# A spline stage on 8 cores: its four-lane chunks filled from the image tile in SBUF instead of from a copy in HBM

### What does this kernel compute?

```python
def _gn(v, G=16, eps=1e-5):
    g = v.reshape(B_, H_, W_, G, C_ // G)
    m = jnp.mean(g, axis=(1, 2, 4), keepdims=True)
    s = jnp.var(g, axis=(1, 2, 4), keepdims=True)
    return ((g - m) / jnp.sqrt(s + eps)).reshape(v.shape)

def _L0_conv_ref(x, grid, W):
    bases = _spline_bases(x, grid, SPLINE_ORDER)      # 8 cubic basis functions of each element
    return jnp.einsum('...ck,ck->...c', bases, W)

x = x + _L0_conv_ref(_gn(x), L0_conv_grid, L0_conv_W)
x = x + _L1_conv_ref(_gn(x), ...)   # spectral layer, with a 32x32 channel mix
x = x + _L2_conv_ref(_gn(x), ...)   # scan over the rows with a 5-tap convolution
x = x + _L3_conv_ref(_gn(x), ...)   # spectral layer
```

### Which lines change?

The copy in HBM, the DMAs that write it and the waits for them go. Each lane of a chunk is filled by four DMAs, one for each column group, that read 32 partitions x 512 columns (64 KB) of X itself; a chunk takes sixteen. The semaphore of a chunk's arrival counts to 256 instead of 64. The three buffers and the wait for the clamps of chunk i-3 stay, and SyncE still issues all of these transfers.

```diff
-    turned_x = nc.dram_tensor("turned_x", [P, 2 * HW], F32, kind="Internal").ap()
...
-        KEPT = 4
...
-        def keep(eng, k):
-
-            eng.dma_start(turned_x[:, k * KEPT * SC:(k + 1) * KEPT * SC],
-                          X[:, k * KEPT * SC:(k + 1) * KEPT * SC]).then_inc(S(f"kept_{k % 4}"), 16)
...
-                    for k in range(3):
-                        eng.wait_ge(copied, (k + 1) * KEPT)
-                        keep(eng, k)
...
         def spline_fetch(eng, chunks):
 
             spread = [S(f"spread_{k}") for k in range(3)]
-            kept = [S(f"kept_{k}") for k in range(4)]
             for i in chunks:
-                k = i // KEPT
-                if i % KEPT == 0:
-                    eng.wait_ge(kept[k % 4], (k // 4 + 1) * 16)
                 if i >= 3:
                     eng.wait_ge(S("clamped"), (i - 2) * 3)
-                src = turned_x[:, i * SC:(i + 1) * SC].rearrange("(q c) n -> c q n", c=C)
                 for rows in range(0, P, C):
-                    eng.dma_start(U4[i % 3][rows:rows + C, :].rearrange("c (q n) -> c q n", q=Q), src)\
-                       .then_inc(spread[i % 3], 16)
-                if i % KEPT == 0 and k + 3 < NSC // KEPT:
-                    keep(eng, k + 3)
+                    for q in range(Q):
+                        eng.dma_start(U4[i % 3][rows:rows + C, q * SC:(q + 1) * SC],
+                                      X[q * C:(q + 1) * C, i * SC:(i + 1) * SC]).then_inc(spread[i % 3], 16)
...
                         if d == 0:
-                            eng.wait_ge(spread[i % 3], (i // 3 + 1) * 64)
+                            eng.wait_ge(spread[i % 3], (i // 3 + 1) * 256)
```

### Where does the old version spend its time?

One profiled execution on the slowest core, in us unless ns is written; L12 is line 12 of the kernel. 1 busy time (PEld: TensorE's weight loads), 2 busy tenths in 40 slices (PEclk: granted clock), 3 DMA queues, 4 the chain that ended last, 5 costly groups with the idle time before them and its releaser, 6 DMA issues. The chain is left out here.

```text
span 1219.7 us, 23726 instructions; the slowest of 8 cores (1215.6 to 1219.7 us)
## 1 busy us (share of the span) xinstructions
PE 1059.4 (87%) x9620; PEld 573.0 (47%) x9620; DVE 899.8 (74%) x1454; ACT 837.8 (69%) x974; POOL 639.2 (52%) x512
## 2 busy tenths in 40 slices
PE   5739999999999989835997489999999998599997
PEld 4512222222222227635765366656666665566665
DVE  5849999999999989745989434444444444899997
ACT  4639999999999986514998245555555553465565
POOL 4006877878878760004886134444444443578773
PEclk9969999999999999955999569999999998598899
DMA  8999999999998820260000000000000001022233
GB/s 246 293 272 229 245 229 223 246 226 223 244 228 193 184 60 2 93 186 8 3 2 1 16 1 1 1 1 1 1 1 2 1 1 70 3 78 105 105 121 147
DMA packets 66460, 130.77 MB, mean 107 GB/s; under 512 B 9984, under 2 KB 10624, under 8 KB 64048
## 3 DMA queue, kind: packets, MB, share of 16 engines
q1 hardware_dynamic: 65520, 128.67, 40.1%
q0 software_dynamic: 832, 0.59, 0.2%
HBM read 95.68 MB, written 33.55 MB: 106 GB/s over the span
## 5 line engine op out<-in xcount | busy, mean ns | idle before, releaser
L567 PE MATMUL ps<-arena,w_taps 128*32 128x512 f32 x3072 | 362.4, 602 | 19.0 <-ACT arena L553 15.2
L553 ACT ACTIVATE arena<-arena,spline_knots 128x2048 f32<-128x2048 f32 x192 | 363.9, 1988 | 14.6 <-DVE arena L499 14.6
L499 DVE TENSOR_SCALAR arena<-arena,spline_knots 128x2048 f32<-128x2048 f32 x192 | 285.3, 1500 | 15.4 <-DMA arena<-turned_x 12.9
L1360 POOL TENSOR_TENSOR images<-images,arena 64x256 f32<-64x256 f32 (+1 forms) x192 | 133.4, 695 | 217.0 <-ACT arena L1321 206.9
L1292 DVE SCALAR_TENSOR_TENSOR arena<-ps,small,arena 128x128 f32<-128x128 f32 (+1 forms) x256 | 90.0, 352 | 198.3 <-PE ps L1426 197.7
L567 PEld LDWEIGHTS ps<-arena,w_taps 128*32 128x32 f32 x3072 | 85.5, 109 | 295.1 <-issue 171.3
L1426 PE MATMUL ps<-arena,w_taps 128*128 128x130 f32 (+1 forms) x1024 | 192.9, 314 | 27.9 <-DVE arena L1292 27.9
L542 POOL TENSOR_TENSOR arena<-arena,images 128x512 f32<-128x512 f32 x64 | 146.6, 2290 | 93.6 <-DVE arena L508 93.5
L998 POOL COPY arena<-images 64x512 f32<-64x512 f32 x128 | 162.4, 1299 | 51.6 <-PE ps L1098 50.7
L1426 PEld LDWEIGHTS ps<-arena,w_taps 128*128 128x128 f32 x1024 | 142.0, 200 | 94.3 <-DVE arena L1292 92.5
L534 POOL TENSOR_SCALAR arena<-images,spline_knots 128x512 f32<-128x512 f32 x64 | 136.4, 2132 | 65.4 <-POOLq L431 65.4
(11 more groups left out here) (152 smaller groups left out, 1205.6 us busy)
## 6 DMA issues: line engine op xcount, KB each, us to landing
arena<-turned_x SPq DMA_DIRECT2D x256, 256.0 KB, 5.6
arena<-in_x SPq DMA_DIRECT2D x64, 256.0 KB, 5.9
turned_x<-images SPq DMA_DIRECT2D x16, 1024.0 KB, 9.1
out<-arena SPq DMA_DIRECT2D x64, 256.0 KB, 2.0
arena<-in_r_pack SPq DMA_DIRECT2D x8, 1024.0 KB, 8.1
arena<-in_k_pack SPq DMA_DIRECT2D x2, 1024.0 KB, 7.3
w_taps<-in_w SPq DMA_DIRECT2D x40, 4.0 KB, 1.6
w_forward<-in_c_dw POOLq DMA_DIRECT2D x1, 128.0 KB, 4.1
```

The source lines that it names most:

```text
L499: eng.tensor_scalar(SQ[n % 4], U4[i % 3], ktab[:, at + d:at + d + 1], ktab[:, at + 3 + d:at + 4 + d], ALU.max, ALU.min).then_inc(clamped, 1)
L553: eng.activation(SQ[n % 4], SQ[n % 4], ACT.Square, bias=ktab[:, at + 8 + d:at + 9 + d]).then_inc(squared, 1)
L567: last = eng.matmul(PS[q * C:(q + 1) * C, i % 4 * 2 + part, :], diag[:, at:at + C], SQ[n % 4][:, q * SC:(q + 1) * SC], start=(d == 0), sto ...
L1360: return eng.tensor_tensor(x, x, r[half, parity, :, :, shift:shift + J], ALU.add)
```

### What were the times without the change?

| what | value |
|---|---|
| time, median of 3 runs | 1223.53 us (1223.51 to 1227.62) |
| the profiled execution's own time | 1221.7 us |
| span of the slowest core | 1219.7 us (cores: 1215.6 to 1219.7 us) |
| busy share of the span: PE / DVE / ACT / POOL | 87% / 74% / 69% / 52% |
| mean granted TensorE clock, cores | 0.918 to 0.926 of full speed |
| HBM read / written by the core | 95.68 MB / 33.55 MB |
| issues that fill U4 | 256 of 256 KB, 5.6 us from issue to landing (median) |
| issues that copy X to HBM | 16 of 1024 KB, 9.1 us from issue to landing (median) |

### Did it help?

The kernel now needs 24.3% more time.

The kernel takes 1521.94 us (median of 6 runs, 1519.29 to 1523.75) against 1224.85 us before (6 runs): the ratio is 1.2431, with a 95% interval of 1.2416 to 1.2446. The profiled execution has a span of 1518.4 us on its slowest core, against 1219.7 us.

What follows compares the result with a forecast made beforehand. The prediction took SyncE's issue queue to bound the spline stage: 64 us + 64 x 7.0 us = 512 us, plus 3 and 12 us, ends it near 527 instead of 456 us, plus 71 us: 1295 us, range 1262 to 1335 us.

Steps and rivals of the forecast that it cites:

- The queue becomes the limit, the three buffers can't hide it: Spline stage: SyncE's queue needs 6.9 to 7.3 us per chunk, the engines 5.84 us; three buffers can't hide a rate.
- An issue takes 0.43 to 0.46 us, whatever it moves: SyncE's queue: four 256 KB issues take 1.72 to 1.80 us, one of 64 KB 0.42 us; size hardly matters.
- Sixteen of them take 7.0 us: Spline stage: a chunk's sixteen issues take 6.9 to 7.3 us, entered in the sum as 64 x 7.0 us.
- The stage is entered near 64 us, and the first clamp starts earlier: Start of spline stage: fetches issued at an estimated 64 us, first clamp near 76 instead of 82.66 us, about 7 us back.
- Some 3 us to land and 12 us for the last chunk: End of spline stage: after the last issue at 512 us, these two put the stage's end near 527 us.
- TensorE's clock holds: Spline stage: TensorE still busy for some four fifths of a chunk, so its clock was expected to hold.
- strongest way to the other side: SyncE's queue: issues faster than 0.36 us each, engines still bound the stage, about 1216 us; faster 0.06, same 0.04.

### Why the direction was right and the size wrong

The kernel became slower by 24% because SyncE's queue became the limit of the spline stage: filling a chunk of 512 columns takes sixteen issues (the instructions by which SyncE starts a transfer) instead of four, and they followed each other after 0.659 us on average, so 10.54 us per chunk where the engines need 5.84 us. From 69.8 us to 744.4 us the queue did nothing but issue, apart from one wait of 4.3 us. That it is the number of issues is shown by keeping the source and halving the number: with eight issues of 128 KB, as many bytes from the same tile (in two of the four column groups the wrong columns), the kernel took 1223.86 us against 1221.43 us before. That it isn't the bytes is shown from the other side: with all sixteen issues cut from 64 KB to 8 KB each it still took 1526.85 us.

The prediction of 1295 us (1262 to 1335) went through these steps:

- **The queue becomes the limit, the three buffers can't hide it: right.** VectorE waited for transfers for 299.9 us, almost exactly the 297 us that were lost, and the queue waited for VectorE for only 4.3 us.
- **An issue takes 0.43 to 0.46 us, whatever it moves: this term was mis-sized.** That size doesn't matter held for issues of one kind: 0.59 us for 8 KB as for 64 KB, 0.58 us for 128 KB. But every issue from which the figure had been read had one end in HBM, and the new ones have both ends in SBUF. Those took 0.59 us, and 0.63 us from the start of one to the start of the next. With the same sixteen issues reading the copy in HBM the issue took 0.42 us, the step was 0.46 us, and the kernel took 1385.65 us. So of the 300 us by which the changed kernel lies above the run of the kernel before that stood beside it (1221.43 us), 164 us came with sixteen issues per chunk as such (with the copy in HBM still written), and about 136 us more with reading SBUF in its place. The trace of the kernel before could have warned of this: issues of 256 KB that load the images took 0.33 us and those of 1 MB that load weights of a later layer 0.54 us, all with one end in HBM, so an issue's time did depend on its kind.
- **Sixteen of them take 7.0 us: too low even for issues that read HBM.** The sum divided the time of four issues in a row by four and took 0.44 us each, but the queue's pace is the step from start to start, 0.46 us, and single long issues of up to 2 us came on top. With the source in HBM the mean was 0.508 us, 8.1 us per chunk; with the source in SBUF 0.659 us, 10.54 us. Over 64 chunks the difference of 10.54 us to 7.0 us is 227 us, of the 233 us by which the stage ended later than the predicted 527 us; some 70 us of them come already with the source in HBM.
- **The stage is entered near 64 us, and the first clamp starts earlier: wrong, but of little weight.** The first issue went out at 69.8 us, and in the kernel before it had been at 68.26 us, so that 64 us had no ground; this is 5.8 us of the stage's later end. The first clamp, at 100.87 us, was later than the 82.66 us of before, since it stands in a block of the program that starts only when SyncE has issued the 48 fetches of the block ahead; with eight issues per chunk it came at 84.57 us. The delay of the clamp isn't an extra term: the queue was busy throughout, and its total sets the end. The earlier start did appear with four issues per chunk from SBUF, with the first clamp at 76.37 us and a time of 1215.78 us.
- **Some 3 us to land and 12 us for the last chunk: right in the sum.** The stage ended 15.2 us after the last issue, but the last chunk's first clamp started already 1.4 us after it, and the chunk took 13.8 us.
- **TensorE's clock holds: wrong, with little effect.** From 125 us to 225 us TensorE was busy for 64 us in 100 instead of 99, and its granted clock was 0.83 on average instead of 1.00: it changed between 1.00 (2.4 GHz; from 147 us to 152 us) and 0.50 (1.2 GHz; from 140 us to 145 us). A matmul of the spline took 729 ns on average instead of 602 ns. With the source in HBM, and so nearer to the predicted pace, TensorE was busy for 74 us in 100, and the clock was 0.93. But with the fetch of a chunk taking 10.54 us, VectorE's waits were for transfers, 299.9 us, and hardly for TensorE, 2.4 us.

The prediction's strongest way to the other side, issues that go out faster than 0.36 us each so that the engines still set the pace, was far off: the shortest of the new issues took 0.507 us.

The Trainium skill, on the page "SBUF — State Buffer", section "The DMA setup-cost knee (why "@ 1 MiB" ≠ asymptote)", says that each transfer pays a fixed 2 us or so whatever its size, mostly for completion, with a smaller part for setting it up. The traces agree roughly: a transfer from SBUF landed 1.7 us after its issue with 8 KB, 2.0 us with 64 KB and 2.5 us with 256 KB. But these 2 us did not set the time here: with 64 KB the next transfer was issued after 0.63 us, so about three were under way at once, while the issues of the queue, 0.59 us each, followed one another.

What stays open: why an issue with both ends in SBUF takes 0.17 us longer than the same one from HBM, and what makes some issues long. In the changed kernel all 24 long ones (19 us in all) start within 0.4 us of a 16 KB packet on a DMA queue that the profile calls "instruction"; that the packets hold them up is likely but not shown. No run spread the sixteen issues over the queues of two engines.

### What carries over to other kernels?

When a change multiplies the number of transfers, count the issues per period on each queue and multiply them by the step from start to start, not by the duration, and compare the product with the period that the engines need; the bytes and the DMA share can look harmless. Take the step from issues of the same kind, with the same shape and both ends where they will lie: here 0.46 us from HBM and 0.63 us from SBUF. A transfer cut in half costs as much to issue as the whole, so fewer, larger transfers from SBUF are the way: eight per chunk kept the engines full. That run put the wrong columns into half of the column groups; a form with eight that fills them rightly was not run.

### What was not expected of the hardware?

- An issue with both ends in SBUF took 0.58 to 0.60 us (median), with 32 or 128 partitions and from 8 KB to 256 KB; with 32 partitions, 64 KB and one end in HBM it took 0.42 us. Other issues with one end in HBM took from 0.33 us (256 KB of the images) to 0.54 us (1 MB of weights).
- 32-partition transfers within SBUF moved 187 GB/s beside full engines, when eight issues of 128 KB per chunk carried them.
- Single issues took up to 1.9 us in the changed kernel and 2.0 us with the source in HBM, where the medians were 0.59 and 0.42 us. In the changed kernel each of the 24 long ones lies at a packet of the "instruction" queue.
